# Order and place of the next layer's two weight loads in a six-layer RWKV tower

### What does this kernel compute?

```python
def time_mix(x, v_first, p, is_first_layer):
    xx = token_shift(x) - x
    xr, xw, xk, xv, xa, xg = [x + xx * p[n] for n in ('x_r', 'x_w', 'x_k', 'x_v', 'x_a', 'x_g')]
    r = xr @ p['W_r']
    w = -softplus(-(p['w0'] + tanh(xw @ p['w1']) @ p['w2'])) - 0.5
    k = xk @ p['W_k']
    v = xv @ p['W_v']
    ...
    y = wkv7(rh, decay, kh, vh, -kk, kk * ah).reshape(B, T, C)     # the recurrence over tokens
    y = group_norm_heads(y, p['ln_x_w'], p['ln_x_b'], H)
    bonus = jnp.sum(rh * kh * p['r_k'], -1, keepdims=True) * vh
    y = y + bonus.reshape(B, T, C)
    return (y * g @ p['W_o'], v_first)

def channel_mix(x, p):
    xx = token_shift(x) - x
    k = x + xx * p['c_x_k']
    k = jnp.square(jax.nn.relu(k @ p['W_ck']))
    return k @ p['W_cv']

for i in range(L):                                                 # L = 6
    att, v_first = time_mix(layer_norm(x, p['ln1_w'], p['ln1_b']), v_first, p, i == 0)
    x = x + att
    x = x + channel_mix(layer_norm(x, p['ln2_w'], p['ln2_b']), p)
```

### Which lines change?

SyncE issues the late set first, at the same place as before. The early set is issued only when the layer's third `z4_made` has been signalled by TensorE. The waits for both landings stay at the end.

```diff
                         if layer:
                             for name, n in (("out_made", 0), ("centring", 0), ("v_new", 0), ("heads_scaled", 0), ("mixed2", 0)):
                                 sp.wait_ge(*at(name, n))
+                        sp.dma_start(late[(layer + 1) % 2][:, :], dram["late"][layer + 1]).then_inc(sm["late_in"], 16)
+                        sp.wait_ge(*at("z4_made", 3))
                         sp.dma_start(early[(layer + 1) % 2][:, :], dram["early"][layer + 1]).then_inc(sm["early_in"], 16)
-                        sp.dma_start(late[(layer + 1) % 2][:, :], dram["late"][layer + 1]).then_inc(sm["late_in"], 16)
                         sp.wait_ge(*at("early_in", 16))
                         sp.wait_ge(*at("late_in", 16))
```

### Where does the old version spend its time?

One profiled execution on the slowest core, in us unless ns is written; L12 is line 12 of the kernel. 1 busy time (PEld: TensorE's weight loads), 2 busy tenths in 40 slices (PEclk: granted clock), 3 DMA queues, 4 the chain that ended last, 5 costly groups with the idle time before them and its releaser, 6 DMA issues. The chain is left out here.

```text
span 346.6 us, 9932 instructions; the slowest of 8 cores (340.4 to 346.6 us)
## 1 busy us (share of the span) xinstructions
PE 313.5 (90%) x4005; PEld 256.9 (74%) x4005; DVE 177.0 (51%) x619; ACT 164.5 (47%) x469; POOL 129.8 (37%) x260
## 2 busy tenths in 40 slices
PE   5899988898989999998998999899989999988994
PEld 2687755675948967896787687877787779776994
DVE  3142113363039554975495539654866467643930
ACT  1324432463647544744474337533763376336820
POOL 0000000988424780458045814580338312002710
PEclk9899999999999999999999999999999999999999
DMA  7999999910039001910291009200840000000000
GB/s 156 327 303 328 326 326 305 313 54 2 0 102 305 17 3 53 307 65 3 68 289 68 2 17 301 106 4 0 258 165 2 2 2 4 2 2 0 4 0 15
DMA packets 5773, 39.90 MB, mean 115 GB/s; under 512 B 736, under 2 KB 1376, under 8 KB 3680
## 3 DMA queue, kind: packets, MB, share of 16 engines
q1 hardware_dynamic: 5728, 39.28, 35.6%
HBM read 39.14 MB, written 0.13 MB: 113 GB/s over the span
## 5 line engine op out<-in xcount | busy, mean ns | idle before, releaser
L91 PE MATMUL psum<-zeros 128*128 128x512 bf16 x203 | 53.7, 388 | 3.4 <-PEq L1625 1.7
L91 PEld LDWEIGHTS psum<-zeros 128*128 128x128 bf16 x203 | 19.0, 99 | 19.3 <-issue 5.0
L1140 POOL TENSOR_TENSOR squared<-kk 128x130 f32<-128x130 f32 x12 | 5.2, 435 | 61.0 <-ACT kk L1562 61.0
L520 POOL MEMSET relu_v_in_columns<- 128x768 f32 x1 | 0.7, 743 | 45.1 <-POOLq L484 45.1
L1080 ACT ACTIVATE squared<-x 128x130 f32<-128x130 f32 x22 | 5.8, 309 | 24.5 <-DVE x L1538 12.8
L1624 ACT ACTIVATE mix_rectified<-psum 128x130 f32<-128x130 f32 x36 | 9.1, 281 | 12.3 <-PE psum L1374 12.3
L1535 DVE TENSOR_TENSOR mix_hidden<-mix_rectified 128x130 f32<-128x130 f32 x36 | 9.3, 295 | 10.9 <-ACT mix_rectified L1624 10.9
L220 POOL TENSOR_TENSOR ffn_weights<-ffn_weights,minus_row_means 128x256 f32<-128x256 f32 x21 | 13.3, 634 | 1.7
L220 POOL TENSOR_TENSOR late_weights<-late_weights,minus_row_means 128x256 f32<-128x256 f32 x21 | 13.2, 627 | 1.7
L1471 DVE TENSOR_TENSOR gram<-psum,consts 128x256 f32<-128x256 f32 x18 | 6.5, 418 | 9.7 <-PE psum L1270 9.7
L211 POOL TENSOR_TENSOR row_sums<-ffn_weights 128x192 f32<-128x192 f32 x12 | 7.2, 598 | 11.3 <-DMA ffn_weights<-late_dram 10.6
(11 more groups left out here) (479 smaller groups left out, 1012.2 us busy)
## 6 DMA issues: line engine op xcount, KB each, us to landing
early_weights<-early_dram SPq DMA_DIRECT2D x6, 1743.5 KB, 10.0
late_weights<-late_dram SPq DMA_DIRECT2D x3, 1797.0 KB, 15.2
ffn_weights<-late_dram SPq DMA_DIRECT2D x3, 1797.0 KB, 15.6
tok_weights_then_experts<-experts_dram SPq DMA_DIRECT2D x1, 5388.0 KB, 26.6
ffn_weights<-ffn_dram SPq DMA_DIRECT2D x1, 2757.0 KB, 31.9
tok_weights_then_experts<-tok_dram SPq DMA_DIRECT2D x1, 2304.0 KB, 21.1
tok_weights_then_experts<-tok_dram SPq DMA_DIRECT2D x1, 1536.0 KB, 11.6
relu_weights<-relu_dram SPq DMA_DIRECT2D x1, 1059.0 KB, 24.5
```

Of the source, the lines that this page charges most:

```text
L91: pe.matmul(psum[:, bank, 0:columns], zeros[:, 0:128], zeros[:, 0:columns], start=True, stop=True)
```

### How long did it take before?

| | |
|---|---|
| median of 3 runs | 348.96 us |
| the profiled execution | 348.84 us, span 346.6 us on core 2 |
| spans of cores 0 to 7 | 342.4, 345.0, 346.6, 342.5, 344.8, 340.8, 340.4, 343.8 us |
| busy share of the span | PE 90%, DVE 51%, ACT 47%, POOL 37% |
| granted TensorE clock of the cores | 0.992 to 1.000 |
| early weight load, issue to landing | 10.0 us (median of 6) |
| late weight load, issue to landing | 15.2 and 15.6 us (medians of 3, one for each slot) |
| data moved from 140 to 150 us, core 2 | 277 GB/s |
| data moved from 150 to 163 us, core 2 | 3 GB/s |

### What was predicted before the run?

The prediction took each core's layers as a dependent chain of small float32 products, with TensorE stalled by weight traffic. It summed 348.96 - 6 + 2 = 344.96, a little more for the other cores' floor: 345.0 us, range 341.5 to 349.0.

### Did it help?

Faster: a run takes 1.1% less time than it did.

The changed kernel takes 343.73 us (median of 4 runs, 343.24 to 344.01) against 348.69 us for the kernel before (median of 4). The ratio is 0.989, 95% interval 0.986 to 0.992; it is taken without the run of 372.31 us before, which fell in a slower state that some executions meet whatever the kernel. The profiled execution took 344.01 us; the slowest span is 342.2 us on core 3, the others lie between 338.3 and 341.4. Core 2, the slowest before with 346.6 us, now has 338.3.

A forecast was written before the change was run, and what follows sets the result against it.

The forecast's parts named there:

- idle pieces without a visible releaser: TensorE stalls ending in "issue" among identical products, such as 1.08 us on core 2: instruction supply held up by weight traffic.
- 6 us in five layers: Gain from removed stalls: core 2 over core 6 by 1.69 us a layer, 5.1 in three, some 6 with two more.
- 2 of the 6 us: Taken back because stalls can partly return, among fewer instructions, where the early set now loads, from near 154.4 to 164.4.
- the earlier centring: GpSimd may start centring the later-needed set some 4.5 us sooner; its weights are wanted a layer later, so no gain.
- the early set, issued late: Starts near 154.4, lands at 164.4 after 10.0 us, wanted at 169.56: about 5 us of slack, so no wait.
- The way to the slower side: Early set takes 15.2 us, lands at 169.6; five layers wait 1 to 2 us each: near 356; over 2% slower 0.04.

### Why was the prediction right?

The main cause, as the runs show it: TensorE ran out of instructions while weights were being loaded through its densest products, and the change takes the weights away from there. With the order of the two loads changed alone the kernel took 349.0 us, as before (349.34). With the order and place of before but loads of only 32 columns in layers 1 to 4 it took 343.38 us, near the changed kernel's 343.73. With the changed kernel's second load moved into the inverse, the string of 64x64 products, it took 356.07 us. TensorE's idle pieces of at least 0.4 us that end in "issue" (in short, its stalls) sum to 0.4 to 3.5 us by core in the six layers of the kernel before, to 0 to 3.9 with the order alone changed, to 7.6 to 10.4 with the load in the inverse, and to nothing in the changed kernel and with the small loads.

That it is instructions that come late can be read from a DMA queue that the profile calls "instruction"; it carries 0.51 MB in 31 packets on a core. I looked at this queue in stretches of 0.4 us through layer 1. These are its first packets there, each found in the stretch that begins at 147.4 us (core 1 before), 139.8 (core 1 with the small loads) and 141.4 (core 1 after); the columns are packets, MB and share of 16 engines in that stretch:

```profile
q8 instruction: 1, 0.02, 14.1%
...
q8 instruction: 1, 0.02, 16.8%
...
q8 instruction: 1, 0.02, 14.2%
```

The last addition to `x` in layer 0, with which layer 1 begins, started at 133.99, 132.48 and 133.39 us in the three kernels. So the block came 13.4 us into the layer in the kernel before, 7.3 us without the traffic, and 8.0 us in the changed kernel: about 6 us late in the same place of the program. Core 1 of the kernel before stalled right then, until 149.90:

```profile
149.90 0.27 PE L1089 MATMUL psum<-r_squared_T_and_one_plus 64*64 64x64 f32 x1 [2.11 <-issue]
```

All other stalls fit this. There are 76 on the eight cores of three kernels: before, with the order alone changed, and with the second load in the inverse. In every one of them a packet of this queue starts 2.0 to 3.4 us before TensorE goes on, in 47 of them 2.2 to 2.4 us, and no packet starts in the last 2.0 us. The profile does not say which engine a packet is for; that it is TensorE's is read from this fixed distance.

The stalls also sit at fixed places of the program and not at fixed times: in layer 3 of the kernel before, cores 1, 4 and 7 all stop at the same product (three timelines):

```profile
221.03 0.34 PE L1266 MATMUL psum<-ar,bk 64*64 64x128 f32 x4 [0.91 <-issue]
...
219.87 0.34 PE L1266 MATMUL psum<-ar,bk 64*64 64x128 f32 x4 [1.17 <-issue]
...
220.11 0.34 PE L1266 MATMUL psum<-ar,bk 64*64 64x128 f32 x4 [1.42 <-issue]
```

The Trainium skill, page "Runtime: NRT & Kernel Launch", section "Instruction fetch mechanics", says that an engine's instructions are refilled in blocks of 16 KiB over a DMA queue of its own, and that crossing a block is mostly hidden. The packets here, 0.51 MB in 31 or 16.5 KB each, agree with the first, and the changed kernel without any such stall agrees with the second; with weights in flight it does not hold, up to 2.1 us at one place before, and the measurement decides.

Point by point:

- The prediction read TensorE's idle pieces without a visible releaser as late instructions held up by weight traffic. Right, by the runs and packets above.
- It took 6 us in five layers as the price of that, from a comparison of core 2 with core 6. Near in size: core 2 needed 142.42 us for layers 1 to 4 before and 137.03 after, 5.4 us less. But they are four layers and not five: in layer 0 no core stalled, before or after. The stalls proper are 3.2 us of the 5.4 on that core. Part of the rest is hidden in how they are counted: two shorter pieces add 0.5 us, and an idle piece is counted only from the modelled end of the last product. At the piece shown as 1.08 us the groups of products start 1.36 us apart (183.15 and 184.51), where they are 0.12 us apart else, so 1.24 us are lost. If each of the six pieces hides 0.16 us like this one, some 0.7 us are left over, which I did not trace.
- It gave 2 of the 6 us back, for stalls that would return behind the inverse. This step missed: next to nothing came back. No core has a stall after, and with the loads nearly gone layers 1 to 4 of core 2 take 136.86 us in place of 137.03; over the eight cores the difference is 0.02 to 0.67 us. Instruction blocks can still come later there: one began 27.2 us into layer 1 on core 1 after, and 24.5 us with the small loads, but TensorE did not run dry.
- The total of 345 us was 1.3 us above 343.73, and the 2 us given back account for more than that. That it came so near is partly luck, because terms that the sum did not have cancel in part. The slowest core before was core 2 and after it is core 3, so the metric compares these two. Layers 1 to 4 are 4.9 us shorter (142.42 to 137.48), but core 3 begins layer 1 at 136.00 where core 2 had begun at 134.83, 1.2 us later, a lag that it brings along from the stages ahead of the six layers; behind layer 4 it is 0.6 us faster. Together the span of the slowest core fell by 4.4 us (346.6 to 342.2), while core 2's own fell by 8.3.
- It gave the earlier centring no value. Right: with the order alone changed GpSimd had it, and the kernel took 349.0 us against 349.34.
- It forecast that the early set, issued late, comes in time: 10.0 us to land and 5 us of slack. In the changed kernel, where it runs alone, it took 6.8 to 10.4 us in the 40 cases of layers 0 to 4 on eight cores, and on core 3 GpSimd's scaling in layer 1 was done at 164.9, 5.4 us ahead of the next layer's 170.32. The way to the slower side took 15.2 us for this landing, the time of the second of two loads issued together; no early set that ran alone came near it.

### What carries over to other kernels?

Idle time of TensorE that ends in "issue" in the middle of a string of equal products is worth a look at what the DMA engines carry at that moment. If it goes with bulk loads, place the loads where few instructions are consumed per microsecond: here the inverse takes about 37 products per microsecond, and the stretch that the early set was moved to 7 to 13 (core 2 after). Look ahead of the dense stretch as well, since the block of instructions that is wanted there is brought in earlier, here 7 to 8 us into the layer and some 6 us ahead of the place where TensorE stalled. Pulling two loads apart is not enough in itself: with the same two loads the kernel took 343.7 or 356.1 us by the place of the second, and 376.5 us (one run) when the wrong one was held back.

### What did the runs show of the hardware?

- A block of instructions can start about 6 us late behind bulk loads of 3.5 MB (13.4 against 7.3 us into the layer). Whether it waits in the DMA engines behind the loads' packets or elsewhere was not tried.
- The wait outlasts the traffic. With the second load in the inverse, a block's packet began between 154.6 and 155.0 us on core 6, the data traffic was at 0 from 155 on, and TensorE went on only at 157.10. In most of the 76 stalls it was 2.2 to 2.4 us from the packet's start to the next product, with data traffic still running or over.
- A stall can cost twice. Behind the stall of 3.32 us of that kernel the granted clock stood at 0.50 from 159 to 161 us, that is at 1.2 GHz in place of 2.4, with TensorE busy all the time. That layer took 38.8 us (136.50 to 175.34) against 34.2 without stalls: 4.6 us more for 3.3 us of stall. It does not always come so. With the order alone changed, core 6 stood still for 2.10 us in layer 1, had 0.50 from 151 to 154 us and took 37.8 us for the layer; core 1 of the kernel before stood still for 2.11 us, kept 1.00 up to 154 us and took 37.0. What decides between the two is not shown. I had expected 346 to 349 us of the kernel with the second load in the inverse, from the stalls alone, and it took 356.07: its stalls were two to three times the largest of the kernel before (7.6 to 10.4 us by core against 3.5), and the clock came on top.
